# A macaron block (feed-forward, attention, feed-forward): the first dispatch by a slot map and gathers, the last attention step and last routing written by hand, four result buffers

## The chip, the cores and the metric

One core of one Trainium2 chip runs the whole program. The metric is device microseconds (us) of one execution, from the program's start to its end. The table below gives three runs; the profile shows one more execution.

## The reference, cut to what matters

`x` is 16 x 256 tokens of 128 float32 values. The block adds half of a routed feed-forward network (FFN), then attention, then half of the same FFN again:

```python
x = x + 0.5 * _L0_ffn_ref(_layernorm(x), ...)
x = x + _L0_attn_ref(_layernorm(x), ...)        # 16 heads of 64, softmax, out = y + z @ w_o
x = x + 0.5 * _L0_ffn_ref(_layernorm(x), ...)
# inside _L0_ffn_ref, over all S = 4096 tokens of the batch:
tokens = _layer_norm(tokens, ln_gamma, ln_beta)
logits = tokens @ gate_weight.T                  # 8 experts
top1 = jnp.argmax(logits, axis=-1)
rank = ...                                       # how many earlier tokens chose the same expert
keep = rank < CAPACITY                           # 256
dispatch = zeros((E, CAPACITY, H)).at[top1, slot].add(tokens * keep[:, None])
h = gelu(einsum('ech,ehi->eci', dispatch, wi))   # 128 -> 512
expert_out = einsum('eci,eih->ech', h, wo)       # 512 -> 128
out = residual + weight[:, None] * expert_out[top1, slot]
```

A token's rank depends on all tokens ahead of it, so no expert's rows are complete before the last token is ranked.

## The kernel before

Everything is written by hand: one instruction stream for each engine (PE is TensorE, ACT ScalarE, DVE VectorE, POOL GpSimd, SP the queue that issues most transfers), with semaphores between them. What stands ahead in an engine's stream holds up what stands behind it.

**First FFN.** The 4096 tokens are routed in four groups of 1024 (`GT` = 8 tiles of 128 tokens, group g). On DVE a list of stages gives the order: `stats`, `norm`, `pick` (the expert, as a one-hot `r_hot`), `final` (the rank among the expert's tokens, and with it `r_dest`, the row of the table `disp` in HBM where the token goes). PE transposes the normed tokens (`transposes`), multiplies by the gate (`logits`) and counts (`ranks`: small bf16 products of `r_hot` with the matrices `before` and `ones`). ACT makes the residual part of each row (`residual`). A row has 258 floats: normed token, residual, token number, weight. POOL then scatters the rows, one indirect transfer for each tile of 128 tokens, 32 in all (`route_scatter`, L354). The table must hold "no token" in unused slots, so SP first writes `empty` over it (`empty_slots`, 4 transfers of 516 KB), ahead of the weights. The residual rows go to `x1_dram` too (L567), and the experts' results will overwrite them there.

**Experts** (`experts`, E = 0 to 7 for the first FFN, 8 to 15 for the second). SP loads 256 rows of an expert from `disp` into one of four buffers `ein` (`sp_rows`, L382). PE transposes them (L390), DVE splits them into a high and a low part (L431 to L438), PE makes the up product (L403 to L405) and after ACT's Gelu (L424) the down product (L415), DVE weighs it and adds the residual (L449) into a result buffer `eres`, and POOL scatters it by token number (`pool_expert_out`, L458, two transfers for an expert). PE's order is: take in E + 2, up E + 1, down E. There are two `eres` buffers, so expert E waits until the scatters of E - 2 have landed.

**Weights for these.** The high parts are made on ACT in this order: attention's `wvh`, `wqh`, `wkh`, then eight `ewi_hi`, then `woh` from `wos`, for which the transfer is the last of SP's queue ahead of the experts. `woh` stands ahead of the first Gelu in ACT's stream. The low parts are made on DVE.

**Attention.** SP loads 512 tokens (`load_x1`) for each of eight batches b, and each batch has eight steps s, one pair of heads each. The steps are software-pipelined over the engines: in step s PE makes the scores of s, the transposes of the probabilities of s - 1 (one unit u = 2s or 2s + 1 for each sequence, `pe_transpose_probs`), the product with V of s - 2 (`pe_z`) and the output product of s - 3 (`pe_o`), and between them the routing of the batch before (`middle`, `route_norm` and others). `run` calls `batch` for b = 0 to 9; batches 8 and 9 have no scores and only drain the pipeline: last probabilities, last V products, last output products, and then the routing of batch 7, which ends in four scatters.

`keep_busy(n, ...)` issues n products whose result nobody reads.

Of the kernel before, what the change touches and what calls it, by code (L numbers as in the profile page):

```python
# [13 lines left out]
P = 128  # L14
D = 128
# [12 lines left out]
BT = TOK // P  # L28
EPS = 1e-5
# [8 lines left out]
ROW_RES, ROW_ID, ROW_WT, ROW = D, 2 * D, 2 * D + 1, 2 * D + 2  # L38

WAIT_YA, WAIT_YT = 5, 4  # L40
WAIT_X, WAIT_ROWS, WAIT_X1, WAIT_NORM = 5, (11, 8), 10, 3
# [3 lines left out]
def macaron_kernel(nc, x, w_q, w_k, w_v, w_o, gate, gamma, beta, wi, wo, ident_in, before_in, ebase_in, rev_in,  # L45
                   tokid_in, empty_in, out):
# [15 lines left out]
    with ctx:  # L62
# [12 lines left out]
        ebase = sb("ebase", [P, NE])  # L75
# [19 lines left out]
        class Routing:  # L95
# [3 lines left out]
            def __init__(self, f, n, ring):  # L99
                self.n, self.ring = n, ring  # L100
                small = ("amul", "lmax",
                         "cmax", "rank", "base", "over", "den", "rden", "half", "d1")
                wide = ("dlt", "exl", "cand", "rk", "rsel", "bsel")
# [16 lines left out]
            def __call__(self, name, i):  # L120
                return self.tiles[name][i if self.ring > 1 else 0]
        rt = [Routing(0, GT, NG), Routing(1, BT, 1)]
        wos = rt[0]("tokT", 0)[:]
        tokid = sb("tokid", [P, NT])
        empty = sb("empty", [P, 4, ROW])
# [7 lines left out]
        ein = [wqk[:, i * 2 * ROW:(i + 1) * 2 * ROW].rearrange("p (c r) -> p c r", c=2) for i in range(3)] + \  # L133
            [sb("ein3", [P, 2, ROW])]
        einT = wqk[:, 6 * ROW:6 * ROW + CAP]
# [3 lines left out]
        eid = [sb(f"eid{i}", [P, 2], I32) for i in range(2)]  # L139
        eres = [sb(f"eres{i}", [P, 2, D]) for i in range(2)]  # L140
# [25 lines left out]

        zh = [sb(f"zh{i}", [P, TOK], F32R) for i in range(2)]
# [8 lines left out]
        disp = [nc.dram_tensor(f"disp{f}", [SLOTS, ROW], F32, kind="Internal").ap() for f in range(2)]  # L176
# [6 lines left out]
        disp_emptied = [sem(f"disp_emptied{f}") for f in range(2)]  # L183
        wqk_hi, wqk_lo, wv_hi, wv_lo = sem("wqk_hi"), sem("wqk_lo"), sem("wv_hi"), sem("wv_lo")
        R = []
        for f in range(2):
            R.append({k: sem(f"f{f}_{k}") for k in (
                "stats", "vare", "var_ready", "rstd_ready", "tok_done", "tT_ps", "tT_ready", "logit_ps",
                "delta_ready", "exl_ready", "hot_ready", "hots", "rank_ps", "final", "slot", "dest_ready",
                "scattered", "first", "x_done", "stored", "rank_read", "aff", "id_set")})  # L190
# [3 lines left out]
        eres_out = [sem(f"eres_out{i}") for i in range(2)]  # L194
# [13 lines left out]
        o_part, oT_ready, o_back_ps, o_added = sem("o_part"), sem("oT_ready"), sem("o_back_ps"), sem("o_added")  # L208
# [1105 lines left out]
```

## Time and profile before

| | |
|---|---|
| three runs, median (lowest to highest) | 743.27 us (742.87 to 743.67) |
| the profiled execution, its own time | 741.65 us |
| its span, first to last instruction | 739.8 us |
| mean granted TensorE clock | 0.956 of full |
| first FFN and weights, to the load of the first attention tokens | 0 to 109.8 us |
| attention with its pipeline full | 116 to 657.5 us |
| its last step, drained, and the last routing | 657.5 to 695.6 us |
| experts of the second FFN, and the end | 695.6 to 739.8 us |

The rows below come from this one execution; sums are made against its 741.65 us. It lies 1.62 us under the median of the three runs.

### The profile page before, as it was taken

The page shows a single profiled execution, that of the slowest core. Times are in us where ns is not written, and L with a number is a line of the kernel's source. Part 1 is how long each engine was busy: PE and PEld are TensorE (multiplying, and loading weights), DVE is VectorE, ACT ScalarE, POOL GpSimd, SP SyncE. Part 2 cuts the span into 40 slices and gives each one's busy share as a digit, 9 for nine tenths or more (in the row PEclk, how much of TensorE's full clock was granted, in tenths as well). Part 3 has the DMA queues.
Part 4 walks back from the last instruction along what each step waited for, and adds up shares of the span by engine and source line. Part 5 has one row for each costly group of instructions (what it writes and reads, how often), then busy time and mean ns, then how long its engine had stood idle before and what let it go on. Part 6 is the DMA issues. An engine that isn't in the chain of part 4 may idle for free.

```text
span 739.8 us, 15978 instructions
## 1 busy us (share of the span) xinstructions
PE 680.3 (92%) x5468; PEld 533.1 (72%) x5468; DVE 525.4 (71%) x1417; ACT 525.5 (71%) x1599; POOL 372.7 (50%) x253
## 2 busy tenths in 40 slices
PE   5981988899999999999999999999999999997793
PEld 3840965677777777877777778777777777774493
DVE  6870525867888778788877887887888786874351
ACT  3660325898788888888988888888888888882231
POOL 4676342445444474546446544646474455543253
PEclk9566999999999999999999999999999999999998
DMA  9972250000000100010001000100000000000230
GB/s 257 326 235 66 68 160 29 16 15 2 1 1 1 30 30 2 1 31 30 1 2 52 1 1 2 38 1 2 16 10 1 2 18 5 1 2 18 75 86 26
DMA packets 37663, 30.78 MB, mean 42 GB/s; under 512 B 4138, under 2 KB 34557, under 8 KB 37584
## 3 DMA queue, kind: packets, MB, share of 16 engines
q1 hardware_dynamic: 32192, 23.14, 10.7%
q0 software_dynamic: 4096, 5.94, 2.4%
q8 instruction: 45, 0.74, 0.4%
q10 hardware_dynamic: 1296, 0.69, 0.3%
q14 instruction: 34, 0.28, 0.1%
HBM read 15.40 MB, written 18.97 MB: 46 GB/s over the span
## 4 chain that ended last, share of the span: by engine, by line
PE 78%; POOL 5%; issue 5%; DVE 4%; DMA 4%; ACT 3%; POOLq 0%; DVEq 0%; SPq 0%; ACTq 0%
PE Z L1161 16%; PE PT L1139 15%; PE SC L1125 13%; PE SC L1108 5%; PE SC L1109 4%; PE SC L1110 4%; POOL disp L354 3%; PE PJ L1172 2%; PE PJ L1174 2%; PE PJ L1173 2%; PE SC L1147 2%; PE SC L1149 2%; PE SC L1148 2%; ACT shared L742 2%; PE PJ L415 1%
## 5 line engine op out<-in xcount | busy, mean ns | idle before, releaser
L634 POOL TENSOR_TENSOR shared<-shared,rsum 128x1024 f32<-128x1024 f32 x128 | 239.8, 1893 | 211.2 <-DVE rsum L934 211.2
L742 ACT ACTIVATE shared<-SC,nbias 128x256 f32<-128x256 f32 x512 | 234.6, 481 | 66.4 <-DVE nbias L925 66.4
L925 DVE TENSOR_REDUCE nbias<-SC 128x2 f32<-128x512 f32 x256 | 160.2, 683 | 9.2 <-PE SC L1125 8.4
L1139 PEld LDWEIGHTS PT<-ident,shared 128*128 128x128 f32 x1024 | 118.3, 141 | 21.8 <-issue 6.4
L1139 PE MATMUL PT<-ident,shared 128*128 128x128 f32 x1024 | 133.0, 273 | 0.8 <-ACT X L752 0.8
L742 ACT ACTIVATION_READ_ACCUMULATOR shared<-SC,nbias 128x1 f32 x512 | 109.1, 213 | 0.0
L752 ACT ACTIVATE X<-PT 128x512 f32<-128x512 f32 x128 | 81.7, 639 | 15.7 <-PE PT L1139 15.7
L941 DVE COPY X<-PT 128x512 f32<-128x512 f32 x128 | 87.3, 682 | 7.2 <-PE PT L1139 7.2
L1125 PE MATMUL SC<-kTh,qTh 64*128 64x256 f32 x512 | 79.2, 305 | 0.3 <-DVE yTl L907 0.2
L934 DVE RECIPROCAL rsum<-sums 128x4 f32<-128x4 f32 x128 | 22.6, 177 | 71.9 <-ACT shared L742 71.6
L1125 PE MATMUL SC<-kTh,qTl 64*128 64x256 f32 x512 | 72.4, 279 | 0.0
L1125 PE MATMUL SC<-kTl,qTh 64*128 64x256 f32 x512 | 72.2, 278 | 0.0
L1161 PE MATMUL Z<-X 128*64 128x256 f32 x512 | 69.4, 392 | 1.7 <-DVE X L941 0.8
L1161 PE MATMUL Z<-X,wqk 128*64 128x256 f32 x512 | 66.2, 379 | 0.0
L915 DVE TENSOR_TENSOR qTl<-SC,qTh 128x512 fp32r<-128x512 f32 x63 | 43.6, 692 | 21.0 <-ACT qTh L725 21.0
L1125 PEld LDWEIGHTS SC<-kTh,qTh 64*128 64x128 f32 x512 | 48.5, 185 | 11.6 <-issue 11.2
L254 POOL TENSOR_TENSOR r_rstd<-r_vars,mhalf 128x8 f32<-128x8 f32 (+1 forms) x12 | 24.9, 2072 | 62.6 <-DVE r_vars L247 62.6
L1161 PEld LDWEIGHTS Z<-X,wqk 128*64 128x64 f32 x512 | 37.0, 137 | 18.2
L1125 PEld LDWEIGHTS SC<-kTh,qTl 64*128 64x128 f32 x512 | 48.8, 186 | 0.0
L1125 PEld LDWEIGHTS SC<-kTl,qTh 64*128 64x128 f32 x512 | 48.7, 186 | 0.0
L946 DVE TENSOR_TENSOR zl<-Z,zh 128x512 fp32r<-128x512 f32 x64 | 43.6, 681 | 2.9 <-ACT zh L760 2.9
L1161 PEld LDWEIGHTS Z<-X 128*64 128x64 f32 x512 | 31.2, 136 | 19.5 <-ACT X L752 2.1
(195 smaller groups left out, 1392.5 us busy)
## 6 DMA issues: line engine op xcount, KB each, us to landing
disp<-empty SPq DMA_DIRECT2D x8, 516.0 KB, 6.4
wqk<-disp SPq DMA_DIRECT2D x12, 258.0 KB, 2.8
X<-in_x_dram SPq DMA_DIRECT2D x4, 512.0 KB, 7.0
ewo<-in_wo_dram SPq DMA_DIRECT2D x8, 256.0 KB, 7.6
x_dram<-shared SPq DMA_DIRECT2D x4, 512.0 KB
X<-in_wi_dram SPq DMA_DIRECT2D x8, 256.0 KB, 5.8
shared<-x_dram SPq DMA_DIRECT2D x8, 256.0 KB, 3.0
out_dram<-r_row SPq DMA_DIRECT2D x8, 256.0 KB, 2.5
```

The source lines that it names most:

```text
L634: nc.gpsimd.tensor_tensor(v, v, bc(rsum[q][:], SEQ), ALU.mult).then_inc(prob_ready, 1)
L742: ins = nc.scalar.activation(prob[u % 4][:, h, c, :], SC[u % 2][h][:, c * SEQ:(c + 1) * SEQ], ACT.Exp, bias=nbias[u % 4][:, k:k + 1], accu ...
L752: nc.scalar.activation(probT[u % 2][0].rearrange("p j q -> p (j q)"), PT[0][:], ACT.Copy).then_inc(pT_even, 1)
L915: nc.vector.tensor_tensor(qTl[:], q_bank(b, s)[:], qTh[:].bitcast(F32), ALU.subtract).then_inc(q_lo, 1)
L925: nc.vector.tensor_reduce(nbias[u % 4][:, 2 * h:2 * h + 2], SC[u % 2][h][:].rearrange("p (c k) -> p c k", c=2), AX.X, ALU.max, negate=True ...
L941: nc.vector.tensor_copy(probT[u % 2][1].rearrange("p j q -> p (j q)"), PT[1][:]).then_inc(pT_odd, 1)
L946: nc.vector.tensor_tensor(zl[s % 2][:], Z[:], zh[s % 2][:].bitcast(F32), ALU.subtract).then_inc(z_lo, 1)
L1108: nc.tensor.matmul(o[:], hi[:, pair], yTh[par][:], start=True, stop=False)
L1109: nc.tensor.matmul(o[:], lo[:, pair], yTh[par][:], start=False, stop=False)
L1125: ins = nc.tensor.matmul(SC[i][h][:, c * SEQ:(c + 1) * SEQ], q[head, rows], k[head, keys], start=n == 0, stop=n == 2)
L1139: ins = nc.tensor.transpose(PT[h][:, j * SEQ + c * P:j * SEQ + (c + 1) * P], prob[u % 4][:, h, c, j * P:(j + 1) * P], ident[:])
L1161: ins = nc.tensor.matmul(Z[DK * h:DK * h + DK, i * SEQ:(i + 1) * SEQ], V[2 * i + j][:, (2 * s + h) * DK:(2 * s + h + 1) * DK], probT[i][h] ...
```

## The change

**First FFN.** The `empty` writes ahead of the weights and the 32 scatters are gone. Instead the ranks are turned into a map from slot to token number on chip. For a tile, `at_rank` is a one-hot of each token's rank over the 256 slots (bf16, `hot_ranks`: six of a group's eight tiles on DVE, two on POOL), `pieces` is the expert one-hot times the two parts of the token number (`token_pieces`, POOL). PE multiplies the two (`token_map`, 16 products a group, summed over all groups in two PSUM banks), and DVE makes row numbers of the sum (`rows_of_slots`, `row_at`). The rows, 257 floats each, are stored in token order in `rows_dram`, group by group, each ahead of two experts' `wi` weights, and POOL gathers them by `row_at`, two indirect transfers for an expert (`pool_gather`). Experts 0 to 3 are gathered at once, and expert e + 4 behind the scatters of expert e. The residual part goes from `rows_dram` to `x1_dram` by one transfer within HBM (L677), which stands ahead of the load of `wos`. `wvh`, `wqh` and `wkh` are made earlier on ACT; half of the `ewi_lo` and the low parts of attention's weights are made on DVE between the experts.

**Last step.** `run` now ends with `tail` in place of the last step and the two draining batches. The probabilities of units 13 and 14 are transposed into the banks of the scores, those of the last step's two sequences are copied into buffers of their own (`probT_last`), the last V product goes in two halves into a third bank, and the last output product starts with the high part alone. The last routing works in halves and single tiles, with one variance operation ahead of the reciprocal root in place of two.

**Result buffers.** `ERING` = 4 of `eres` in place of 2. `disp` is one table, used by the second FFN alone, and emptied at the start of attention.

On POOL, in the first FFN, before (`wvl` is a weight's low part, `x_dram` is `x1_dram`, `shared` holds the rows):

```order
L254 TENSOR_TENSOR r_rstd<-r_vars,mhalf 128x16 [waits f0_var_ready] x3
L354 DMA disp<-shared,r_dest 2048x258 [waits f0_dest_ready,f0_x_done,disp_emptied0]
L354 DMA disp<-shared,r_dest 2048x258 x7
...
L620 TENSOR_TENSOR wvl<-wv,wvh 128x1024 [waits wv_hi]
L458 DMA x_dram<-eres,eid 4096x128 [waits eres_ready,eid_ready,f0_stored]
L458 DMA x_dram<-eres,eid 4096x128 [waits eres_ready]
```

and now, from the last group's one-hots on (here `shared` is both `ein` and `eres`):

```order
L377 TENSOR_SCALAR at_rank<-slots,r_rank 128x256 [waits map_ps,rank_set]
L377 TENSOR_SCALAR at_rank<-slots,r_rank 128x256
L548 DMA shared<-rows_dram,row_at 128x257 [waits rows_stored2,rows_stored1,rows_stored3,rows_stored0,row_at_ready]
L548 DMA shared<-rows_dram,row_at 128x257 x7
L538 DMA x_dram<-shared,row_at 4096x128 [waits eres_ready,x1_stored]
L538 DMA x_dram<-shared,row_at 4096x128 [waits eres_ready]
L548 DMA shared<-rows_dram,row_at 128x257 [waits eres_ready]
L548 DMA shared<-rows_dram,row_at 128x257
L538 DMA x_dram<-shared,row_at 4096x128 [waits eres_ready] x2
```

32 scatters left the stretch ahead of the experts, 8 gathers came into it, and 8 more stand between the scatters of experts 0 to 3.

On SP, the queue of transfers between the `wo` weights and the first tokens of attention, before:

```order
L567 DMA x_dram<-shared 128x8x128 [waits f0_x_done] x4
L571 DMA X<-in_wi_dram 128x512 [waits f0_tok_done]
L571 DMA X<-in_wi_dram 128x512 x7
L573 DMA r_tokT<-in_w_o_dram 128x8x128 [waits f0_logit_ps]
L382 DMA wqk<-disp 128x2x258 [waits f0_scattered,f0_stored,wqk_lo]
```

and now (`r_tokT` is `wos`):

```order
L671 DMA rows_dram<-shared 128x8x257 [waits weight_set,f0_x_done,f0_tok_done]
L674 DMA X<-in_wi_dram 128x512 x2
...
L677 DMA x_dram<-rows_dram 4096x128 [waits rows_stored2,rows_stored3,rows_stored1,rows_stored0]
L679 DMA r_tokT<-in_w_o_dram 128x8x128 [waits f0_logit_ps]
L686 DMA shared<-x_dram 128x4x128 [waits eres_out2,eres_out3,eres_out1,eres_out0]
```

A transfer of the whole table within HBM, which waits for all four stores, now stands ahead of `wos`.

On PE, from the third-last transposes of probabilities (`PT<-ident,shared`, unit 13) to the last output product (`PJ<-zh,...`, `PJ<-zl,...`), before:

```order
L1139 MATMUL PT<-ident,shared 128x128 x8
L1161 MATMUL Z<-X 64x256 x4
L1161 MATMUL Z<-X,wqk 64x256 x4
L1139 MATMUL PT<-ident,shared 128x128 x8
L1172 MATMUL PJ<-zh,woh 128x512
...
L1139 MATMUL PT<-ident,shared 128x128 x8
L1161 MATMUL Z<-X 64x256 x4
L1161 MATMUL Z<-X,wqk 64x256 x4
L1172 MATMUL PJ<-zh,woh 128x512
```

and now, from the transposes of unit 14 on:

```order
L1413 MATMUL SC<-ident,shared 128x128 x8
L1441 MATMUL Z<-X 64x256 x4
L1441 MATMUL Z<-X,wqk 64x256 x4
L1455 MATMUL PJ<-zh,woh 128x512
...
L1413 MATMUL PT<-ident,shared 128x128 x8
L1441 MATMUL SC<-wv,X 64x256 x4
L1441 MATMUL SC<-r_tokT,wqk 64x256 x4
L1455 MATMUL PJ<-zh,woh 128x512
```

The transposes of unit 14 moved ahead of the second-last V product, and the last V product left the bank `Z`.

The diff, cut to what the next section speaks of:

```diff
-WAIT_X, WAIT_ROWS, WAIT_X1, WAIT_NORM = 5, (11, 8), 10, 3
+WAIT_X, WAIT_ROWS, WAIT_X1 = 5, (2, 8), 10
+WAIT_O, WAIT_NORM, WAIT_PICK = 2, 16, 4
...
+        def hot_ranks(eng, engine, g, tiles, done):
+
+            eng.wait_ge(rank_set, g + 1)
+            if g:
+                eng.wait_ge(map_ps, g)
+            for j in tiles:
+                ins = engine.tensor_scalar(at_rank[:, j, :], slots[:], rt[0]("rank", g)[:, j:j + 1], None, ALU.is_equal)
+            ins.then_inc(done, 1)
...
+        def pool_gather(pool, e):
+
+            if e >= 4:
+                pool.wait_ge(eres_ready, 2 * (e - 3))
+            for c in range(2):
+                nc.gpsimd.indirect_dma_start(
+                    out=ein[e % 4][:, c, 0:ROWG], out_offset=None, in_=rows_dram[:, :],
+                    in_offset=bass.IndirectOffsetOnAxis(row_at[:, c, e:e + 1], 0), bounds_check=NT * P - 1,
+                    oob_is_err=False).then_inc(rows_in[e % 4], 16)
...
-            sp.wait_ge(empty_in_done, 16)
-            empty_slots(0)
+            sp.dma_start(wv[:], w_v).then_inc(watt_in, 16)
...
+            pool.wait_ge(row_at_ready, 1)
+            for g in range(NG):
+                pool.wait_ge(rows_stored[g], 16)
+            for e in range(4):
+                pool_gather(pool, e)
+            pool.wait_ge(x1_stored, 16)
             for e in range(NE):
                 pool_expert_out(pool, e, x1_dram[:, :])
-            pool.wait_ge(disp_emptied[1], 16 * (SLOTS // P // 4))
+                if e + 4 < NE:
+                    pool_gather(pool, e + 4)
...
+            def token_map(g):
+
+                pe.wait_ge(pieces_set, g + 1)
+                pe.wait_ge(hots_dve, g + 1)
+                pe.wait_ge(hots_pool, g + 1)
+                for j in range(GT):
+                    for c in range(2):
+                        ins = nc.tensor.matmul(MAPS[c][:, 0:2 * NE],
+                                               at_rank[:, j, c * P:(c + 1) * P],
+                                               pieces[g % 2][:, j, :, :].rearrange("p e k -> p (e k)"),
+                                               start=g == 0 and j == 0, stop=g == NG - 1 and j == GT - 1)
...
+            split_up(0)
+            split_up(1)
+            rows_of_slots()
+            split_up(2)
+            split_up(3)
```

## Rows read from the trace of the kernel before

**Rows 1.** The page's second part: the clock in 40 equal slices.

```profile
PEclk9566999999999999999999999999999999999998
```

**Rows 2.** Stages: length, then busy us of each engine, clock, DMA share, GB/s.

```profile
44.00:72.00 28.00, 12.36 (x22) 5.10 (x22) 8.72 (x11) 7.28 (x10) 21.36 (x19) 0.68 0.37 113
72.00:109.80 37.80, 34.68 (x250) 31.02 (x251) 16.75 (x48) 11.05 (x18) 16.14 (x16) 0.93 0.41 127
116.00:657.50 541.50, 536.47 (x4473) 421.18 (x4472) 431.19 (x1043) 460.12 (x1470) 278.24 (x164) 1.00 0.04 11
698.40:731.70 33.30, 28.37 (x240) 27.43 (x240) 17.03 (x48) 9.56 (x16) 16.20 (x16) 1.00 0.26 77
```

**Rows 3.** The chain that ended last, around 70 us: start, us, what.

```profile
67.22 2.10 DMA disp<-shared,r_dest
69.41 2.59 DMA wqk<-disp
...
74.24 0.55 PE SC L403
```

**Rows 4.** Groups of instructions, 0 to 120 us: POOL's scatters.

```profile
L354 POOL DMA_INDIRECT disp<-shared,r_dest x32 | 33.2, 1038 | 9.6 <-issue 9.5
```

**Rows 5.** Timeline of DVE: start, us, instruction, count.

```profile
24.52 2.19 DVE L273 TENSOR_SCALAR shared<-X,r_mv,r_rstd 128x128 f32<-128x128 f32 x8
...
43.01 0.22 DVE L337 TENSOR_REDUCE r_rank<-r_rsel 128x8 f32<-128x64 f32 x1
...
51.46 0.69 DVE L867 TENSOR_TENSOR ewi_lo<-X,ewi_hi 128x512 fp32r<-128x512 f32 x1 [0.21 <-ACT ewi_hi L710]
```

**Rows 6.** Timeline of PE: first and last of the last group's 44 rank products.

```profile
41.04 0.22 PE L366 MATMUL Z<-r_hot,before 128*128 128x8 bf16 x2 [1.35 <-DVE r_hot L297]
...
41.84 0.54 PE L368 MATMUL Z<-r_hot,ones 128*128 128x8 bf16 x15
```

**Rows 7.** Timeline of ACT, 52 to 76 us.

```profile
52.25 1.06 ACT L712 ACTIVATE woh<-r_tokT 128x1024 fp32r<-128x1024 f32 x1 [0.82 <-DMA r_tokT<-in_w_o_dram]
53.32 1.28 ACT L424 ACT_TABLE_LOAD   x1
75.90 0.60 ACT L424 ACTIVATE shared<-SC 128x512 f32<-128x512 f32 x1 [21.29 <-PE SC L405]
```

**Rows 8.** Timeline of PE: first half of the down products of experts 0 and 1.

```profile
78.67 1.05 PE L415 MATMUL PJ<-ewo,shared 128*128 128x128 f32 x8
...
82.10 1.05 PE L415 MATMUL PJ<-ewo,shared 128*128 128x128 f32 x8
```

**Rows 9.** Tile `x_dram`, 80 to 115 us: scatters (ns min/median/max, first, last start), landing.

```profile
L458 POOL DMA_INDIRECT x_dram<-eres,eid x16: 969/972/1118, 81.0 to 107.6; - x16
...
DMA to landing us min/median/max: 2.2/2.8/6.8
```

**Rows 10.** The chain that ended last, 107 to 116 us.

```profile
107.56 2.18 DMA x_dram<-eres,eid
109.80 2.65 DMA shared<-x_dram
...
114.11 1.05 POOL c_rs L628
```

**Rows 11.** Windows of 2 us in the first experts, columns as in rows 2.

```profile
98.00:100.00 2.00, 2.00 (x20) 2.00 (x20) 0.38 (x2) 0.62 (x2) 0.97 (x1) 1.00 1.01 333
...
102.00:104.00 2.00, 0.96 (x8) 0.99 (x9) 0.76 (x4) 0.09 (x1) 0.27 (x1) 1.00 0.00 0
```

**Rows 12.** The chain that ended last, 666 to 686 us.

```profile
666.03 1.95 PE Z L1161 x16
...
675.57 0.25 PE PJ L1174
...
679.81 1.68 POOL r_rstd L254
...
684.51 1.04 PE SC L1195 x8
```

More of the change, by code:

```diff
@@ L120, in __call__ @@
             def __call__(self, name, i):
+                if name == "row" and self.ring == 1 and i == NSB - 1:
+                    return row_last
                 return self.tiles[name][i if self.ring > 1 else 0]
@@ L124, in macaron_kernel @@
         tokid = sb("tokid", [P, NT])
+        tile1 = sb("tile1", [P, NT])
+        slots = sb("slots", [P, CAP], BF16)
+        slots_f = shared[NG - 1][:, 0:CAP]
+        at_rank = sb("at_rank", [P, GT, CAP], BF16)
+        pieces = [sb(f"pieces{i}", [P, GT, NE, 2], BF16) for i in range(2)]
+        slot_map = sb("slot_map", [P, 2, NE, 2])
+        no_token = sb("no_token", [P, 2, NE])
+        row_no = sb("row_no", [P, 2, NE])
+        row_at = sb("row_at", [P, 2, NE], I32)
         empty = sb("empty", [P, 4, ROW])
@@ L174, in macaron_kernel @@
         Z = ctx.enter_context(nc.psum_tensor("Z", [P, 512], F32))
-        disp = [nc.dram_tensor(f"disp{f}", [SLOTS, ROW], F32, kind="Internal").ap() for f in range(2)]
+        disp = nc.dram_tensor("disp", [SLOTS, ROW], F32, kind="Internal").ap()
+        rows_dram = nc.dram_tensor("rows_dram", [NT * P, ROWG], F32, kind="Internal").ap()
         x1_dram = nc.dram_tensor("x1_dram", [NT * P, D], F32, kind="Internal").ap()
@@ L514, in at, with run, steps_of @@
             return b * UNITS + u
-        def run(eng, batch):
-            for b in range(NSB + 2):
+        LAST = NSB - 1
+        LAST_STEP = (LAST, NS - 1)
+        def run(batch, tail):
+            for b in range(NSB):
                 batch(b, b % 2)
+            tail(LAST, NS - 1, LAST % 2)
+        def steps_of(b):
+            return range(NS - 1) if b == LAST else range(NS)
         def seq(b):
@@ L636, in batch @@
             def batch(b, par):
-                for s in range(NS):
+                for s in steps_of(b):
                     if s == 1 and valid(b + 1):
@@ L777, in batch @@
             def batch(b, par):
-                for s in range(NS):
+                for s in steps_of(b):
                     nb, ns = next_step(b, s)
@@ new lines, in split_attention @@
+            def split_attention(part):
+                if part < 2:
+                    dve.wait_ge(wqk_hi, part + 1)
+                else:
+                    dve.wait_ge(wo_hi, 1)
+                if part == 0:
+                    nc.vector.scalar_tensor_tensor(wql[:], wq, SCALE, wqh[:].bitcast(F32), ALU.mult,
+                                                   ALU.subtract).then_inc(wqk_lo, 1)
+                elif part == 1:
+                    nc.vector.tensor_tensor(wkl[:], wk, wkh[:].bitcast(F32), ALU.subtract).then_inc(wqk_lo, 1)
+                else:
+                    nc.vector.tensor_tensor(wol[:], wos, woh[:].bitcast(F32), ALU.subtract).then_inc(wo_lo, 1)
@@ L955, in batch @@
             def batch(b, par):
-                for s in range(NS):
+                for s in steps_of(b):
                     nb, ns = next_step(b, s)
@@ L1204, in batch @@
             def batch(b, par):
-                for s in range(NS):
+                for s in steps_of(b):
                     nb, ns = next_step(b, s)
@@ L1247, in batch @@
                         pe_transpose_probs(tb, 2 * ts + 1)
-                    if not valid(b) and valid(b - 1) and s == 4:
-                        keep_busy(WAIT_NORM, SC[0][1], some_weights)
                 left[:] = [(kind, db - 1) for kind, db in left]
```

483 lines of the change are left out of this document (361 added, 122 removed).

## The prediction, made blind

> **What bounds the kernel now.** I read the clock row first, then the table by stage, then the chain that ended last through both ends, and then each engine's timeline there. The clock is below full only in the first and last slices [rows 1]. In 116 to 657.5 us PE is busy 536.5 of 541.5 us [rows 2]: that stage is PE-bound, and the change leaves its instructions as they are, so I keep it. What can move is the front (to 109.8 us) and the end. In 44 to 72 us PE works 12.4 of 28 us, and that is `keep_busy`; POOL works 21.4 of them [rows 2]. The reader is to see one chain there: 32 scatters, 33.2 us busy plus 9.6 us between, 1.34 us each [rows 4], the last starting at 67.22 and landing 2.10 later, then a load of rows of 2.59, and the first up product at 74.24 [rows 3]. The experts follow: 3.43 us from one down product to the next [rows 8], with a stall near the end, where DVE works 0.38 of 2 us while the DMA engines are full [rows 11]; the last scatter starts at 107.56, lands at 109.74, and the first tokens are loaded 2.65 after 109.80 [rows 10].
>
> **The map in place of the scatters.** The ranks of the last group were complete at 43.23 (43.01 + 0.22) [rows 5].
> - Later ranks: six one-hots a group on DVE. No row shows one; the nearest is the norm of 128 floats, 2.05 us for eight back to back (24.52 to the next instruction at 26.57), 0.26 each [rows 5]. Below it is 0.17, above it 0.43. I take 0.26: 1.55 a group, less about 0.7 us of small operations that went. PE gets 16 bf16 products a group; 44 rank products took 1.34 us [rows 6], 0.03 each, so 0.6 with their latency, and three such maps stand ahead of the last ranks. Together: 1.8 us later, 45.05.
> - One-hots of the last group: 1.55, and 0.3 for POOL's two beside them: 46.9. Then two `ewi_lo` splits (0.69 each, less when back to back [rows 5]), 1.25, which hide the last map's 0.6; then two PSUM reads and three steps on 16 values, 0.9. `row_at` at 49.05. Bounds 47 to 51.
> - Stores: the last group's weight is there at about 43.5; 1.05 MB at 333 GB/s [rows 11] is 3.2 us, with 2 us to land 48.7. So the gathers start at about 49.1, not earlier than the map.
>
> **The first expert.** An indirect transfer costs POOL 0.97 plus 0.3, 1.28 us back to back; a gather is not in the trace, so I take a scatter's price (a gather generates as many rows). Expert 0 and 1 need four: the fourth starts at 49.05 + 0.9 + 3.85 = 53.8. Landing is 2.2 to 6.8 us [rows 9], the long ones beside a full queue, as here. I take 3.0: 56.8. Up product 57.5, ready for Gelu 1.66 later (75.90 - 74.24 [rows 3, 7]) at 59.2. But in ACT's stream `woh` (1.06) and the table load (1.28) stand ahead of Gelu [rows 7], and before they lay at 52 to 55 us, hidden by the scatters. That cover is gone. `wos` now stands behind the store of the last rows, 0.5 MB of weights and the 2.1 MB copy within HBM: at 333 GB/s these are 1.6, 6.3 and then 1.6 us, from 48.7 on with gathers between; `wos` lands at 60.5 and Gelu starts at 62.9. So **wos is late next**. The bounds are 59.2 (not late) and 65. Expert 1's up product is done in the meantime, so expert 0's down product starts at 64.2 and the first scatter (81.0 against 78.67 before [rows 8, 9]) at 66.5.
>
> **POOL sets the experts' pace.** From there POOL's stream is scatters of expert e, then gathers of e + 4, for e = 0 to 3: 16 transfers, the last gather starting 15 x 1.28 = 19.2 us later, at 85.7. On PE, take in 7 stands ahead of up 6, down 5, up 7, down 6, down 7, which is 2.5 x 3.43 = 8.6 us. The scatters took 969 to 1118 ns [rows 9], the longest beside VectorE's work; the splits now lie between the experts, so I add 0.8. Landing 2.5: 89.0. Down 7 ends at 97.6, the last scatter starts 2.1 later (as before: 107.56 against 105.46, POOL one expert behind) at 99.7, lands at 101.9. Before it was 109.74. **Front: -7.8 us.** The four result buffers take away the stall of [rows 11], which is already in this count, since it restarts from POOL's pace. With `wos` on time and the shortest landings it is -13; with the slow ends of each bound -4.
>
> A rule of the Trainium skill speaks against this change: "SBUF — State Buffer", section "Who interferes with whom", says that VectorE in a mode that uses both ports and GpSimd exclude one another, also while GpSimd writes descriptors for its transfers. Each of the eight `eTh` casts would then lengthen an issue by up to its own 0.3 us, 2.4 us in all, where the rows' 969 to 1118 ns would give 0.6. By the rule the sum would be some 1.6 us less.
>
> **The last step.** Before: `z` of step 6 starts at 666.03, the last output product ends at 675.82, the root starts at 679.81 and takes 1.68, logits start at 684.51 and take 1.04 [rows 12].
> - To the last output product: DVE now picks the experts ahead of the maxima, +0.66. ACT's and DVE's copies of unit 13 and the low part of step 5 still gate `z` 6, at 665.8. Behind it the transposes of unit 14 are done already (-1.0), the last V product starts on its first half while the second is copied (-0.8), the last output product starts on its high part (-0.6), and the copy waits around unit 15 shrink (-0.4). End 672.8: -3.0. Bounds -1.5 and -4.
> - Halves in back transposes and sums: -0.2. One variance operation less: -0.2. The root of 128 x 4 takes 1.05 [rows 10] for 1.68 [rows 12]: -0.6. From the root's end (681.49) to the logits' end (685.55) it took 4.06; with transposes behind each tile and half copies I count 2.75: -1.3. Small operations in the pick: -0.2.
>
> **End: -5.5 us**, bounds -3 and -7. The scatters and the second FFN's experts behind it keep their 33.3 us [rows 2]: their waits on `eres` are under 0.3 us. Nothing else is charged: the emptying of `disp` moved under the attention, where the DMA share is 0.04 [rows 2]; if a token load were caught behind it, a few us once.
>
> **Sum:** -7.8 - 5.5 = -13.3, so the profiled execution's 741.65 would be 728.4. It lies 1.62 below the median of the three runs; I apply the difference to the median: 743.27 - 13.3 = **730.0**.
>
> **Rivals.**
> - *wos is on time and the gathers land in 2.2 us*: for it, the copy within HBM may share the engines better than I count, and POOL's gathers may hold up nothing. Front -12, end -6: 725. Against it: the queue is served in order and the DMA share was at 1.0 with 2.1 MB in it [rows 11].
> - *Gathers take longer to issue beside VectorE, or the last step is held by ACT's copies as before*: each of 12 transfers on the path 0.3 more is 3.6 us, or the end gives 3 less. 733 to 737, say 734.5.
> - *The clock falls in the experts.* At POOL's pace PE works 3.43 of 5.1 us. If the granted clock went to half, 3.43 would be 6.9, +1.8 us for four experts: 737. Against it: in 102 to 104 us PE was busy 0.96 of 2 us and the clock stayed at 1.00 [rows 11].
> - *Slower than before*: a gather costs POOL much more than a scatter. Four are ahead of the first product and eight between the experts, 12 on the path; at 1.1 us more each (2.4 for 1.28) the whole gain is gone, at 1.5 more it is 748. For it: no row of a gather. Against it: the scatters' price did not depend on where the rows went.
> - *The change does nothing*: the map is late by so much that experts start where they did. The map would have to cost 18 us more than its 6, and no operation in it has such a price.
>
> **How the numbers follow.** Forecast (727 to 733): 0.48. Earlier `wos`, 725: 0.24. Dearer issue or a shorter gain at the end, 734.5: 0.18. Clock, 737: 0.04. Slower, 748: 0.04. No change: 0.02. The range 723 to 736 leaves out the last three and the edges. About 0.2% is what three runs can tell from no change: faster by more 0.94, within 0.02, slower by more 0.04.
>
> **What would show it.** In the changed profile: `row_at` written at 47 to 51 us; 8 gathers at 1.28 us from there; ACT idle ahead of `woh` for `in_w_o`, table load and first Gelu behind it at 61 to 65; scatters and gathers alternating without a gap until about 86; the first x1 load at 99 to 105 in place of 109.8; from the end of the last output product to the end of the logits about 7.3 us in place of 9.7 (685.55 less 675.82 [rows 12]); the clock at 1.0 from the second expert on. The prediction is wrong if Gelu waits for PE and not for the table, if POOL idles between experts 1 and 3, or if a gather takes over 1.6 us.

## The result and the profile after

The changed kernel takes 739.05 us (median of 5 runs, 738.57 to 739.90) where the kernel before takes 743.27 beside it; the ratio is 0.9955, 95% interval 0.9938 to 0.9972. So it is faster, by about 0.45%, and not by the 1.8% of the forecast; 739.05 lies outside the range of 723 to 736. The profiled execution took 739.27 us with a span of 737.2 (before: 741.65 and 739.8).

First the same stages as in [rows 2], cut where the stages of this kernel end.

```profile
core 0: us, PE busy (x) PEld busy (x) DVE busy (x) ACT busy (x) POOL busy (x), PEclk, DMA share, GB/s
...
44.00:72.00 28.00, 15.32 (x144) 12.27 (x145) 11.73 (x36) 8.96 (x15) 12.51 (x13) 0.67 0.65 193
72.00:111.00 39.00, 28.60 (x189) 25.87 (x188) 15.79 (x34) 7.88 (x13) 25.36 (x24) 0.82 0.17 49
118.00:657.50 539.50, 534.46 (x4458) 419.75 (x4458) 427.39 (x1024) 458.96 (x1468) 277.52 (x164) 1.00 0.04 12
```

The attention is as it was. The scatters and their 33 us are gone, yet the stage of the experts now ends at 111 us where it ended at 109.8: TensorE works 28.6 of 39 us in it, at a granted clock of 0.82 on average, where it worked 34.7 of 37.8 at 0.93. POOL is not full either. Nobody is busy, so a chain goes round between the engines. The chain that ended last shows it (start, us, what):

```profile
44.54 5.98 DMA rows_dram<-shared
...
51.22 13.33 DMA r_tokT<-in_w_o_dram
64.57 1.06 ACT woh L853
65.64 1.28 ACT L501
66.94 1.09 ACT shared L501 x2
68.08 1.17 PE PJ L492 x8
...
70.50 0.09 POOL x_dram L538
...
75.11 3.22 DMA shared<-rows_dram,row_at
78.38 0.69 PE SC L467 x2
79.07 0.21 PE PT L480
...
81.63 1.49 PE PJ L492 x8
...
84.29 0.16 POOL x_dram L538
...
88.82 3.70 DMA shared<-rows_dram,row_at
...
108.81 2.19 DMA x_dram<-shared,row_at
```

The reader should see that the same steps come round again: scatter of expert 0 (70.50), gather of expert 4 behind it in POOL's stream (the second one issued at 75.11, landed at 78.33), take in 4 on TensorE (78.38), up product 3 (79.07), down product **2** (81.63), scatter of expert 2 (84.29), gather of expert 6 (88.82), and so on. Scatters 0, 2 and 4 start at 70.50, 84.29 and 98.29: 13.8 and 14.0 us for two experts, where [rows 8] had 3.43 for one. POOL's own timeline has the waits in brackets:

```profile
46.22 2.02 POOL L377 TENSOR_SCALAR at_rank<-slots,r_rank 128x256 bf16<-128x256 bf16 x2 [1.51 <-DVE r_rank L369]
51.52 1.29 POOL L548 DMA_INDIRECT shared<-rows_dram,row_at  x1 [3.28 <-DMA rows_dram<-shared]
53.11 1.00 POOL L548 DMA_INDIRECT shared<-rows_dram,row_at  x1 [0.30 <-issue]
...
84.29 1.02 POOL L538 DMA_INDIRECT x_dram<-shared,row_at  x1 [2.42 <-DVE shared L527]
85.61 1.41 POOL L538 DMA_INDIRECT x_dram<-shared,row_at  x1 [0.30 <-issue]
...
88.82 1.91 POOL L548 DMA_INDIRECT shared<-rows_dram,row_at  x1 [0.31 <-issue]
...
98.29 1.02 POOL L538 DMA_INDIRECT x_dram<-shared,row_at  x1 [2.27 <-DVE shared L527]
```

and windows of 2 us show what TensorE's waits do to its clock (columns as above):

```profile
74.00:76.00 2.00, 0.00 (x0) 0.00 (x0) 1.69 (x2) 0.00 (x0) 1.69 (x2) 0.97 0.32 97
76.00:78.00 2.00, 0.00 (x0) 0.00 (x0) 0.00 (x0) 0.00 (x0) 1.59 (x2) 0.50 0.24 68
...
80.00:82.00 2.00, 2.00 (x11) 2.00 (x11) 0.47 (x2) 0.93 (x2) 1.56 (x2) 0.50 0.25 66
```

TensorE is idle from 73.6 to 78.4; the granted clock goes from full (2.4 GHz) to 0.50 (1.2 GHz) in that gap, and the up product behind it runs at half speed, 11 matmuls in 2 us in place of 20. It happens again behind 87.6 us: the clock is 0.50 from 90 to 96 us.

The end, for comparison with [rows 12]:

```profile
674.74 0.49 PE PJ L1459
...
678.75 1.05 POOL r_rstd L780
...
681.47 1.14 PE PJ L1590 x8
...
690.43 2.10 DMA disp<-shared,r_dest
```

The last output product ends at 675.23, the root starts 3.5 us later and takes 1.05 (1.68 before), the logits end at 682.61. Counted from the first `c_st` (113.84; 112.47 before) the parts of the span are:

| part | before | after | moved | forecast |
|---|---|---|---|---|
| to the first `c_st` | 112.47 | 113.84 | +1.4 | -7.8 |
| to the end of the last output product | 563.35 | 561.39 | -2.0 | -3.0 |
| to the end of the logits | 9.73 | 7.38 | -2.35 | -2.3 |
| to the landing of the last scatter to `disp` | 10.05 | 9.92 | -0.1 | -0.2 |
| to the end of the span | 44.20 | 44.67 | +0.5 | 0 |

### The profile page after: what moved, and what is told of

Its sections match the earlier page's. It is cut to its first block, busy times and chain, and to the rows that moved or that the text cites. A ratio compares the mean times of both kernels' runs of the same rounds, so it can differ in the third digit from the quotient of the medians.

```text
span 737.2 us, 16098 instructions
## 1 busy us (share of the span) xinstructions
PE 678.8 (92%) x5552; PEld 538.5 (73%) x5552; DVE 528.0 (72%) x1396; ACT 525.1 (71%) x1601; POOL 370.1 (50%) x254
## 4 chain that ended last, share of the span: by engine, by line
PE 79%; DMA 6%; DVE 6%; ACT 3%; issue 3%; POOL 2%; POOLq 0%; SPq 0%; DVEq 0%; ACTq 0%
PE Z L1441 15%; PE PT L1413 14%; PE SC L1398 13%; PE SC L1381 5%; PE SC L1383 4%; PE SC L1382 4%; PE PJ L1455 2%; PE PJ L1459 2%; ACT shared L883 2%; PE SC L1421 2%; PE PJ L1456 2%; PE SC L1422 2%; PE SC L1423 2%; DMA r_tokT<-in_w_o_dram 2%; PE PJ L492 2%
## 5 line engine op out<-in xcount | busy, mean ns | idle before, releaser
L1413 PEld LDWEIGHTS PT<-ident,shared 128*128 128x128 f32 x1008 | 116.6, 141 | 21.1 <-issue 5.9
L1413 PE MATMUL PT<-ident,shared 128*128 128x128 f32 x1008 | 131.0, 273 | 0.8 <-ACT X L893 0.8
L1143 DVE COPY X<-PT 128x512 f32<-128x512 f32 x125 | 85.3, 683 | 5.0 <-PE PT L1413 5.0
L893 ACT ACTIVATE X<-PT 128x512 f32<-128x512 f32 x125 | 80.0, 640 | 11.9 <-PE PT L1413 11.9
L1398 PEld LDWEIGHTS SC<-kTh,qTh 64*128 64x128 f32 x512 | 48.5, 185 | 11.6 <-issue 11.2
L284 POOL TENSOR_TENSOR r_rstd<-r_vars,mhalf 128x8 f32<-128x8 f32 (+1 forms) x11 | 23.2, 2115 | 52.6 <-DVE r_vars L277 52.6
## 6 DMA issues: line engine op xcount, KB each, us to landing
x_dram<-rows_dram SPq DMA_DIRECT2D x1, 2048.0 KB, 11.6
```

Of the source, the lines that this page charges most:

```text
L893: nc.scalar.activation(probT_of(b, u, 0).rearrange("p j q -> p (j q)"), t_banks(b, u)[0][:], ACT.Copy).then_inc(pT_even, 1)
L1143: nc.vector.tensor_copy(probT_of(b, u, 1).rearrange("p j q -> p (j q)"), t_banks(b, u)[1][:]) \
L1398: ins = nc.tensor.matmul(SC[i][h][:, c * SEQ:(c + 1) * SEQ], q[head, rows], k[head, keys], start=n == 0, stop=n == 2)
L1413: ins = nc.tensor.transpose(banks[h][:, j * SEQ + c * P:j * SEQ + (c + 1) * P], prob[u % 4][:, h, c, j * P:(j + 1) * P], ident[:])
```

## The experiments

Every kernel was timed against the kernel before in the same session; the ratio to compare with is the changed kernel's 0.9955.

| kernel | us | ratio | 95% interval |
|---|---|---|---|
| output weights ahead of the copy (1) | 740.86 | 0.9962 | 0.9946 to 0.9977 |
| down product ahead of take in (2) | 753.52 | 1.0136 | 1.0112 to 1.0160 |
| eight input buffers (3) | 727.39 | 0.9795 | 0.9771 to 0.9818 |
| 1 and 3 together (4) | 727.26 | 0.9778 | 0.9751 to 0.9804 |
| clock kept (5) | 737.26 | 0.9927 | 0.9906 to 0.9947 |
| before, new end alone (6) | 739.47 | 0.9948 | 0.9932 to 0.9965 |
| before, four result buffers alone (7) | 742.23 | 0.9989 | 0.9976 to 1.0003 |
| 4 and more edits (8) | 727.77 | 0.9798 | 0.9780 to 0.9815 |
| rows' store alone in the queue (9) | 725.89 | 0.9757 | 0.9743 to 0.9770 |
| copy held (10) | 742.28 | 0.9986 | 0.9971 to 1.0000 |
| 3 and early splits (11) | 726.79 | 0.9782 | 0.9760 to 0.9805 |
| 11, 1 and 10 filling products (12) | 727.11 | 0.9781 | 0.9757 to 0.9806 |

**1. Output weights ahead of the copy.** The chain named `wos` as the last to arrive, as the forecast had it.

```diff
+            sp.wait_ge(R[0]["logit_ps"], NG)
+            sp.dma_start(wos, w_o.rearrange("(a p) d -> p a d", p=P)).then_inc(wo_in, 16)
             for g in range(NG):
                 sp.wait_ge(rows_stored[g], 16)
             sp.dma_start(x1_dram[:, :], rows_dram[:, ROW_RES:ROW_RES + D]).then_inc(x1_stored, 16)
-            sp.wait_ge(R[0]["logit_ps"], NG)
-            sp.dma_start(wos, w_o.rearrange("(a p) d -> p a d", p=P)).then_inc(wo_in, 16)
```

> The changed kernel with the load of the output weights (wos) issued ahead of the copy within HBM instead of behind it. Theory (the weights are late, and the loop of scatter, gather and take in starts from the first Gelu): woh starts at about 56 us in place of 64.57, the first Gelu no longer waits for ACT but for the first up half, at about 64.0 in place of 66.94, and everything behind it moves with it: -2.9 us, 736.2. Rival (the time is set by the gathers' landing and by PE, so the first Gelu's delay is given back before the last scatter): 739, no change. A second rival: the copy within HBM now ends 1.6 us later and holds the first scatter: 0 to -1.5.

It gained nothing: 0.9962 against 0.9955, intervals that overlap. ACT's timeline of this run:

```profile
54.22 1.06 ACT L853 ACTIVATE woh<-r_tokT 128x1024 fp32r<-128x1024 f32 x1 [1.05 <-DMA r_tokT<-in_w_o_dram]
55.29 1.28 ACT L501 ACT_TABLE_LOAD   x1
65.42 0.60 ACT L501 ACTIVATE shared<-SC 128x512 f32<-128x512 f32 x1 [8.85 <-PE SC L482]
```

The table is loaded 8.85 us before Gelu has anything to do. The store of the last rows landed 1 us later (7.00 us in place of 5.98), the gather of expert 1 took 6.61 us beside the copy and was taken in at 63.42, up product 0 and most of up product 1 ran at a clock of 0.50 (to 68 us), and down product 0 began at 68.88 where it had begun at 68.08. In the changed kernel TensorE had waited only 0.81 us for that Gelu when down product 0 began. So the late weights were the last of several waits that end within a microsecond, and taking one away is worth nothing. (This profile is of an execution of 741.56 us at a mean clock of 0.943. Six of the twelve executions had 0.950 or more and took 737.5 to 740.9 us; none of them reached 736.2 either.)

**2. Down product ahead of take in.** A test of the loop by TensorE's order.

```diff
-                if E + 2 < E0 + NE:
+                if E + 2 < E0 + NE and f == 1:
                     take_in(E + 2)
                 if E + 1 < E0 + NE:
                     up(E + 1)
                 down(E)
+                if E + 2 < E0 + NE and f == 0:
+                    take_in(E + 2)
```

> The changed kernel with, in the first FFN alone, expert E's down product and the sum behind it put ahead of the take in of expert E + 2 on TensorE and VectorE (transposes of expert 4 no longer stand ahead of down product 2). Theory (a loop: scatter 0, gather 4, take in 4, down 2, scatter 2, gather 6, some 14 us for two experts): scatter 2 starts behind the gathers of expert 5, at about 82 in place of 84.3, the loop now takes three experts, POOL sets the pace again, the last scatter lands 3 to 6 us earlier than 111.0: 733 to 736. Rival (the pace is POOL's issue time for 16 transfers or the gathers' landing, the order on TensorE is no matter): within 1 us of 739. Against a gain: each up product now starts behind its own take in, up to 1.2 us for an expert.

Both were wrong: it is 1.8% slower than the changed kernel. The function orders VectorE too, and there take in E + 2 now stands behind the sums of E and the splits that follow them. The chain, from the run's trace:

```profile
85.14 1.71 PE PJ L492 x8
...
88.50 0.68 DVE ewi_lo L1031
89.18 1.14 DVE wkl L1059
...
92.02 0.55 PE SC L480
...
94.92 1.71 PE PJ L492 x8
```

Down product, splits, take in, up product and down product follow one another with nothing beside, 9.8 us for one expert at half clock. The run shows that the order on TensorE and VectorE matters, but it replaced one loop by a dearer one, and it says nothing on the first.

**3. Eight input buffers.** This cuts the loop by data and not by order: four more buffers lie in free parts of the row buffers, all 16 gathers are issued in one run, and no gather waits for a result. (Semaphores of the four stores are merged for it.)

```diff
+        ein8 = ein + [shared[q][:, (i + 2) * 2 * ROW:(i + 3) * 2 * ROW]
+                      .rearrange("p (c r) -> p c r", c=2) for q in (1, 3) for i in range(2)]
...
-            if e >= 4:
-                pool.wait_ge(eres_ready, 2 * (e - 3))
...
-            for e in range(4):
+            for e in range(NE):
                 pool_gather(pool, e)
             pool.wait_ge(x1_stored, 16)
             for e in range(NE):
                 pool_expert_out(pool, e, x1_dram[:, :])
-                if e + 4 < NE:
-                    pool_gather(pool, e + 4)
```

> The changed kernel with eight input buffers in the first FFN (four more in free parts of the row buffers), so that all 16 gathers are issued in one run and the scatters behind them. Theory (the loop costs the front its gain): the gathers start at 51.5 and end at 72.3, the first Gelu stays at 66.9 because of wos, the experts then run at TensorE's 3.43 us each, down product 7 ends at about 94, the last scatter starts at 96 and lands at 98 to 99 in place of 111.0: -12 us, 727. Rival (landings of gathers or the clock set the pace): the gain stays under 4 us.

727.39 for 727. Of POOL's timeline the first and last transfers, and the two long ones:

```profile
51.70 1.29 POOL L551 DMA_INDIRECT shared<-rows_dram,row_at  x1 [3.43 <-issue]
...
73.66 1.02 POOL L543 DMA_INDIRECT x_dram<-shared,row_at  x1 [0.30 <-issue]
...
78.22 1.95 POOL L543 DMA_INDIRECT x_dram<-shared,row_at  x1 [0.30 <-issue]
...
81.91 1.95 POOL L543 DMA_INDIRECT x_dram<-shared,row_at  x1 [0.30 <-issue]
...
95.95 0.98 POOL L543 DMA_INDIRECT x_dram<-shared,row_at  x1 [0.31 <-issue]
```

The first scatter is 3.2 us **later** than in the changed kernel, the last one 12.9 us earlier (95.95 for 108.81). Here nothing waits between the transfers, and TensorE is busy almost throughout at a clock of 1.00 from 68 us on:

```profile
76.00:80.00 4.00, 3.82 (x34) 3.61 (x33) 3.76 (x9) 1.20 (x2) 3.39 (x3) 1.00 0.12 37
```

The loop was worth the whole expected gain of the front and more. Part of the 12.9 us is the eight gathers that the forecast itself had placed between the scatters, and that now stand ahead of the first one.

**4. Both.**

> Both: the output weights ahead of the copy within HBM and eight input buffers. Theory: the first Gelu at about 64.0, down product 7 ends at about 91.5; POOL's 32 transfers of 1.30 from 51.5 on are done at 93.1, so that POOL ends last: the last scatter lands at about 95.5: -15.5 us, 723.5. If the output weights are no matter once the loop is gone: the same as with eight buffers alone, 727.

The last scatter starts at 96.39, so POOL is done at 97.4 where 93.1 was expected: the gathers started at 52.05, 0.5 us late, and the 32 transfers took 35.0 us where 0.98 each would be 31.4. The early weights bring nothing that can be told here either (0.9778 against 0.9795, intervals that overlap).

**5. The clock kept.** Ten filling products of 256 columns in each of the two waits of the loop, and eight in place of two ahead of the experts.

```diff
-WAIT_X, WAIT_ROWS, WAIT_X1 = 5, (2, 8), 10
+WAIT_X, WAIT_ROWS, WAIT_X1 = 5, (8, 8), 10
...
+            if E in (4, 6):
+                for _ in range(10):
+                    nc.tensor.matmul(SC[0][E % 2][:, CAP:2 * CAP], ewo[0][:, 0, :], ewo[0][:, 0:2, :], start=True,
+                                     stop=True)
```

> The changed kernel with filling products on TensorE in its waits of the first FFN: 8 in place of 2 ahead of the experts, and 10 of 256 columns ahead of take in 4 and take in 6, into an unused part of the bank. Theory (the granted clock falls to 0.50 in each wait of the loop, and then take in, up and the first half of down cost 0.69 + 2.55 + 1.5 us in place of 0.44 + 1.44 + 0.9, some 2 us twice): the last scatter lands at about 107 in place of 111.0, and the time is 735. Rival (the clock is no matter, the loop is landing and POOL's issue): 739.

```profile
76.00:78.00 2.00, 2.00 (x11) 1.77 (x10) 0.92 (x1) 0.00 (x0) 1.49 (x2) 1.00 0.27 66
...
80.00:82.00 2.00, 2.00 (x20) 2.00 (x19) 1.26 (x3) 0.98 (x2) 1.47 (x2) 1.00 0.13 39
```

The clock stays at 1.00, and scatters 0, 2 and 4 start at 71.73, 83.67 and 96.36: 11.9 and 12.7 us for two experts in place of 13.8 and 14.0. So the clock is 3.2 us of the loop; 1.2 us of it is lost again ahead of the first scatter, as the weights landed 1.2 us later in this run, and more behind scatter 4: the last scatter starts at 108.22, 0.6 us earlier. The ratio falls from 0.9955 to 0.9927, some 2 us, with intervals that overlap. What is left of the loop at full clock, about 12 us for two experts, is the round through POOL's transfers, the landing and the three steps on TensorE.

**6. The new end alone**, in the kernel before: its last step and last routing from the changed kernel, its front as it was.

> The kernel before with the new last step and last routing alone; its front with map and gathers is not in. By the trace of the changed kernel the stretch from the first c_st to the last scatter's landing became 2.0 + 2.35 + 0.1 = 4.5 us shorter. If that is the end's own work: 743.0 - 4.5 = 738.5, so the whole gain of the change is the end's, and its front gives nothing. Rival (the end's gain hangs on the front's four result buffers or on where disp is emptied): over 741.

739.47, ratio 0.9948 for 0.9955: with the old front the kernel is as fast as with the new one. In its trace the logits take from 676.53 to 683.90, 7.4 us, as in the changed kernel, and the chain has the same rows:

```profile
676.04 0.49 PE PJ L1319
...
682.77 1.13 PE PJ L1450 x8
```

All that the change gained is its end. In this trace the first `c_st` comes at 114.10, with the old front, where the kernel before had 112.47 in its one profile. So single executions differ by as much as the two fronts, and the +1.4 us of the table is no measured loss: the new front is worth nothing that can be told.

**7. Four result buffers alone**, in the kernel before (`E % 2` becomes `E % 4` in the ring of `eres` and `eid`, which lie in `shared[1]`).

> The kernel before with four result buffers in place of two in both FFNs (in the row buffer of group 1) and nothing else. Theory: the stall of 98 to 103.7 goes, but TensorE's own pace of 3.43 us puts the end of down product 7 at 104.5 at best in place of 105.46: -1 to -1.5 us. If the stall is all lost time: -3 us or more. If the landing beside the emptying of disp returns as another wait: 0.

-0.1%, at the edge of what can be told. The stall of [rows 11] is gone: at 102 to 104 us TensorE works 2.00 of 2 us where it worked 0.96, and the DMA engines had been as full before (a share of 1.00 at 98 to 100 us). What the stall cost is small, as TensorE's own pace comes right behind it:

```profile
102.00:104.00 2.00, 2.00 (x21) 2.00 (x20) 1.06 (x4) 1.14 (x2) 1.05 (x2) 1.00 0.28 72
```

**10. The copy held** (told here, since it belongs to 1): the output weights first, and the copy only when the gathers of four experts are there.

```diff
+            for i in range(4):
+                sp.wait_ge(rows_in[i], 32)
             sp.dma_start(x1_dram[:, :], rows_dram[:, ROW_RES:ROW_RES + D]).then_inc(x1_stored, 16)
```

> The changed kernel with the output weights ahead of the copy within HBM (as in the run with that alone, which gained nothing) and the copy issued only when the gathers of the first four experts have landed. Theory (the eight gathers and the copy share one set of DMA engines; whichever goes first, the first scatter needs both): gather 1 lands in about 3 us in place of 6.6, the first Gelu starts at about 60 in place of 65.4, but the copy then ends only at 63.5 + 8 = 71 to 72 and holds the first scatter at 71 to 72 in place of 71.2, so the time stays at 739 to 741. Rival (the copy is short once it is alone, 6.3 us at 333 GB/s): the first scatter at 69 to 70, 738.

```profile
62.20 2.83 DMA shared<-rows_dram,row_at
65.11 9.49 DMA x_dram<-rows_dram
```

The first eight gathers land in a median of 2.8 us in place of 6.1, the first Gelu starts at 61.85, and the first scatter at 75.40: the copy takes 9.5 us with nothing beside it, 2.1 MB at 221 GB/s, and holds it. That is 4.9 us later than in the changed kernel; 3.4 us of it are left at the last scatter (112.23), and by the ratios 2.3 us in the time. The first scatter has to wait for the copy, and a copy that starts only behind the gathers is no longer hidden behind the first expert's work.

**8, 9, 11, 12. What lies behind the loop.** Edits on top of the eight buffers: splits of `wql` and `wkl` right behind the map (8, 9, 11, 12), other places in SP's queue for the up products' weights 4 to 7 (8: behind the last rows; 9: issued when the last rows have landed), `wos` ahead of the copy (8, 9, 12), 12 or 10 filling products ahead of the second FFN's experts (8: 12; 9 and 12: 10).

```diff
             split_up(2)
             split_up(3)
+            split_attention(0)
+            split_attention(1)
...
-                if 1 <= E < 4:
-                    split_attention(E - 1)
+                if E == 3:
+                    split_attention(2)
```

> Eight input buffers and the output weights ahead of the copy, as in the run with both, and four more edits: the last weights of the up products behind the last rows in the queue (rows stored about 1.5 us earlier, so the gathers start at about 50.2 in place of 52.0), the two splits wql and wkl on VectorE at 51 to 53 us in place of beside the scatters (two scatters of 1.95 us become 1.1), and 12 in place of 8 filling products ahead of the second FFN's experts (clock there at 1.0 from the first up product, -1 us). Theory (POOL with its 32 transfers sets the front's end): -1.6 - 1.6 - 1.0, 723. Rival: those transfers are lengthened by other work of VectorE as much, and the time stays at 727.

> Eight input buffers; the store of the last rows alone in the queue (weights 4 to 7 of the up products, the output weights and the copy are issued when it has landed); wql and wkl split on VectorE right behind the map; 10 filling products ahead of the second FFN's experts. Theory (the store of the last rows takes 6.0 us to land in the changed kernel and 7.3 with 1.5 MB issued behind it, so it is what lies beside it in the queue): it lands by 48.5, the gathers start right behind the map at about 50.0 in place of 51.7, 31 transfers of 1.36 later the last scatter starts at 92.2 and lands at 94.4; with the clock at the second FFN 0.7 less: 727.4 - 3.7 - 0.7 = 723.0. Rival (landing is a matter of the store itself, not of its neighbours): gathers at 51 to 52, 726.

> Eight input buffers, and the splits wql and wkl on VectorE right behind the map instead of behind the sums of experts 1 and 2; nothing else. In the run with eight buffers alone the transfer issued 0.11 us behind the start of wkl took 1.95 us in place of 0.98, and the one behind wol too, and 31 transfers took 44.25 us where 31 x 1.28 would be 39.7. Theory (VectorE's operations with two inputs in SBUF hold up GpSimd's transfers): the 1.95 beside wkl and the 1.5 beside wql go, only wol's stays, the last scatter starts at about 94.8 in place of 95.95: 726. Rival (by then TensorE's pace and not POOL sets the end): the long transfers go and POOL waits for sums instead, time unchanged at 727.4.

> The same with the output weights ahead of the copy and 10 in place of 8 filling products ahead of the second FFN's experts; the last rows' store keeps its place between the weights. Expected by the theory: the first Gelu at 65.4 in place of 66.9, the last scatter starts at 94.5, and the first up product of the second FFN at full clock gives 0.7 to 1.3: 725, the same as with the rows' store alone in the queue (725.9), if that edit was worth nothing. Rival (the store alone in the queue was what made that run faster): 727.

In 11 the transfers of 1.51 and 1.95 us beside `wql` and `wkl` went with these splits. The split of `wol` stayed at 82.08, and there it mattered that the transfer was issued 0.33 us ahead of it and not behind it as in 3: it took 1.27 us. POOL then waits for sums, as the rival of 11 said:

```profile
81.75 1.27 POOL L543 DMA_INDIRECT x_dram<-shared,row_at  x1 [0.30 <-DVE shared L532]
83.32 0.98 POOL L543 DMA_INDIRECT x_dram<-shared,row_at  x1 [0.30 <-issue]
85.92 0.98 POOL L543 DMA_INDIRECT x_dram<-shared,row_at  x1 [1.61 <-DVE shared L532]
```

The 32 transfers are busy 33.0 us in place of 35.8, and the last one starts at 96.00 where it started at 95.95. The store of the last rows lands in 5.61 us with nothing beside it (9), 5.98 in the changed kernel, and 7.34 with four weights and `wos` behind it (8): alone it is hardly shorter, and in 9 it was issued 0.8 us later, so the gathers of 9 started at 52.04 and not at 50.0. In 8 the 12 filling products ended at 685.4, behind the first rows' landing; the kernel is no faster than 4 (0.9798 against 0.9778). In 12 the ten filling products did not keep the clock in the profiled execution (0.59 at 686 to 690 us, where 9 with as many had 1.00), and the time is that of 11 and not the 725 expected. 9 is the fastest at 725.89, but its lead over 11 (0.9757 against 0.9782, intervals that overlap) is not shown to be any single edit.

## Why the prediction was wrong

**The step that failed** is "POOL sets the experts' pace": "From there POOL's stream is scatters of expert e, then gathers of e + 4 ... 16 transfers", without a gap. In the same part the text lists TensorE's order, "take in 7 stands ahead of up 6, down 5", and does not follow what it means one step earlier: take in 4 stands ahead of down product 2, whose result is what scatter 2, and behind it gather 6, wait for. With four input buffers two experts cost one full round: scatter 0, gather 4, its landing, take in 4, up product 3, down product 2, its sum, scatter 2. Experiment 3 shows it: with the loop cut and nothing else made faster, the last scatter starts 12.9 us earlier. Two of the signs that the forecast named for being wrong were there: POOL idles 2.42 us between experts 1 and 3, and one gather took 1.91 us, over 1.6.

The front, term by term: the last scatter was to land at 101.9 and landed at 111.0, 9.1 us later.
- *The map*: `row_at` written at 49.75 for 49.05. The last ranks were complete at 46.12 for 45.05, 1.1 us late, and the steps behind them took 0.4 less than counted. Six one-hots on VectorE took 1.71 us for 1.55. The two on POOL took 2.02 for the 0.3 beside them, and the last map products waited for POOL until 48.38; this was covered by the stores.
- *The stores*: landed at 50.52 for 48.7. The last weights were there at 44.45 and not at 43.5, and 1.05 MB took 5.98 us to land where I had 5.2. The gathers started at 51.52: +2.4.
- *A gather at a scatter's price*: right, 1.00 + 0.30 us in the first run of eight. The rival of a gather at 2.4 us is out. The one of a dearer issue beside VectorE had the size nearly right (3.6 us; 3.1 were measured, 0.8 of them in the sum), but it explains 2.3 of the 9.1 us.
- *First Gelu* at 66.94 for 62.9, first scatter at 70.50 for 66.5: **+4.0**. `wos` landed at 64.55 for 60.5, so "wos is late next" named the last arrival rightly, but experiments 1 and 10 show that it was no bound: the gathers beside the copy landed in a median of 6.1 us (I took 3.0), up product 0 ran at half clock, so that TensorE was ready only 0.81 us ahead of Gelu, and the copy needs 9.5 us by itself.
- *First scatter to last gather*: 24.5 us for 20.0, **+4.5**. Waits of the loop, 2.1 of it (2.42 less the usual 0.3). The rest is long transfers: these 16 took 18.8 us, 3.1 more than 16 x 0.98, where I had added 0.8.
- *Last gather to last landing*: 16.0 for 15.4, **+0.6**, with the second wait of the loop in it.
- *The clock.* This rival, put at 0.04, did come true inside the loop: 0.50 at 76 to 82 and 90 to 96 us. I argued against it from a window in which TensorE was busy 0.96 of 2 us; the gaps of the loop are 4.8 us with nothing. By experiment 5 it is 3.2 us of the loop's two rounds. It follows from the loop and is no cause beside it: in 3 the clock stayed at 1.00 without any filling.

On the rule from the Trainium skill, "SBUF — State Buffer", section "Who interferes with whom": it was set against 0.6 to 0.8 us from rows, and by it the sum would have been 1.6 us less. Measured are 3.1 us. The casts to `eTh`, on which I worked it out, are not where it is lost: the longest transfers lie beside VectorE's splits of two SBUF operands,

```profile
84.94 1.21 DVE L1057 TENSOR_TENSOR wkl<-wqk,wkh 128x1024 fp32r<-128x1024 f32 x1
...
88.63 1.22 DVE L1059 TENSOR_TENSOR wol<-r_tokT,woh 128x1024 fp32r<-128x1024 f32 x1
```

against the scatter of 85.61 with its 1.41 us and the gather of 88.82 with its 1.91. Six of the 16 transfers took 1.14 us or more. Each of the six was issued while VectorE worked at an instruction with two SBUF operands, and each ended 0.87 to 0.92 us behind the end of that instruction: the later in the split a transfer is issued, the less it is lengthened. So a loss was rightly to be feared, but for another instruction than the one I named. The same section of the Trainium skill says that an instruction of VectorE with two SBUF inputs contends with one of GpSimd that reads SBUF, and not with one that only writes it. In this trace the issue of an indirect transfer is held, 1.91 us for 0.98; whether by its read of the row numbers, which lie in SBUF, no run here shows.

**The end** came out by its mechanisms, with a smaller gain in its first part. The logits' part was -2.35 for -2.3: one root of 128 x 4 in 1.05 us for 1.68, halves, and transposes behind each tile. Up to the last output product only -2.0 came for -3.0, inside the bounds of -1.5 and -4: `z` of step 6 started at 667.64, 1.6 us behind [rows 12] with a start 1.4 us later, and from there to the end of the last output product it took 7.6 us in place of 9.8. The term "nothing else is charged" missed 0.5 us: the first up product of the second FFN ran at a clock of 0.64 (696 to 700 us) and took 2.9 us for 1.5, where in the kernel before the clock was full. By experiment 6 the end alone is worth 0.5%, or 3.9 us.

## What to carry to other kernels

When a transfer is issued by an engine whose stream also holds results, write down each engine's order for two rounds and follow one result through all of them: a ring of four buffers that is refilled behind a result, with a take in that stands two experts ahead on TensorE, is a loop of two experts, whatever each engine's busy time says. Cut such a loop with buffers; a change of order moves the work of every engine that shares it, as experiment 2 did. And where a chain names a late load, look at what arrives within the next microsecond before moving it; in this front, with its DMA queue full, several things were late together.

## What the runs showed of the hardware

- A gather of 128 rows of 1028 bytes costs GpSimd what a scatter of such rows costs: 0.99 to 1.00 us and 0.30 between, in a row of eight of which only the first took 1.29.
- A comparison of 128 x 256 bf16 with one value for each partition took 0.285 us on VectorE and 1.01 on GpSimd.
- A copy within HBM of 4096 pieces of 512 bytes, 2.1 MB, took 9.5 us alone and 11.6 beside eight gathers; the eight gathers beside it landed in a median of 6.1 us, without it in 2.8.
- Indirect transfers of GpSimd issued 0.1 to 0.2 us behind the start of VectorE's subtraction of two 128 x 1024 operands in SBUF (1.22 us) took 1.91 to 1.95 us in place of 0.98; issued 0.67 us behind its start one took 1.41, and issued 0.33 us ahead of it (in 11) one took 1.27.
